# A fused attention and feed-forward block on one core: one layer-norm step a round later, and two evacuations in another order

## What was changed

`F_MOMENTS_AT` gives the rounds of the last group in which the mean and variance of the second and third feed-forward chunk are taken on VectorE (`moments`) and turned into inverse deviations on GpSimd (`inverse_deviations`). The third chunk's go from the seventh round (6) to the eighth (7). In the program of ScalarE, the copy of the attention output from PSUM (`values_out`) is put behind the evacuation of keys and queries in two rounds: the sixth of the first group and the seventh of the last. Nothing of what is computed changes.

```diff
-        F_MOMENTS_AT, F_NORMAL_AT = (3, 6), 4
+        F_MOMENTS_AT, F_NORMAL_AT = (3, 7), 4
...
                 else:
                     exponentials(n * 2, 2 * u)
-                if not (first and u < 3):
+                late_out = first and u == PAIRS - 3 or last and u == PAIRS - 2
+                if not (first and u < 3 or late_out):
                     values_out(n - 2, (u - 2) % PAIRS, False)
                 if not (last and u == PAIRS - 1 or first and u < 2):
                     evacuate(("k", *pair_after(it, u)))
                     evacuate(("q", *pair_after(it, u)))
+                if late_out:
+                    values_out(n - 2, (u - 2) % PAIRS, False)
```

## What the kernel has to compute

```python
def block(x):                       # x: (32, 256, 128)
    h = silu(layernorm(x) @ W1.T + b1) @ W2.T + b2
    q, k, v = split(h @ Wg.T + bg)  # 16 heads of 64
    dots = einsum('bhid,bhjd->bhij', q, k) * 64 ** -0.5
    dots = where(j >= i + 64, -inf, dots)
    o = einsum('bhij,bhjd->bhid', softmax(dots), v)
    x = x + o @ Wo.T + bo
    h = gelu(layernorm(x) @ fw1 + fb1, exact)   # 128 -> 512
    return x + h @ fw2 + fb2
```

## Baseline

| | before |
|---|---|
| time, median of 3 | 1141.55 us (1141.1 to 1141.56) |
| time of the profiled execution | 1141.13 us |
| its span in the trace | 1139.3 us |
| TensorE matmul busy | 1131.8 us (99%) |
| VectorE busy | 900.9 us (79%) |
| ScalarE busy | 1016.0 us (89%) |
| GpSimd busy | 856.4 us (75%) |
| TensorE share of the chain that ended last | 95% |

### Profiler output for the unedited kernel

How to read it: one execution, slowest core, us unless ns; L and a number is a source line. 1 busy time by engine, 2 the same in 40 slices (tenths; PEclk the granted TensorE clock), 3 DMA queues, 4 the chain that set the end, 5 groups by cost and what they waited for, 6 DMA issues and landing times.

```text
span 1139.3 us, 32975 instructions
## 1 busy us (share of the span) xinstructions
PE 1131.8 (99%) x9553; PEld 933.6 (82%) x9553; DVE 900.9 (79%) x3533; ACT 1016.0 (89%) x3076; POOL 856.4 (75%) x1695
## 2 busy tenths in 40 slices
PE   8999999999999999999999999999999999999998
PEld 7788888888888888888888888888888888887887
DVE  8878777788777778777787777777777787887996
ACT  7989898888989898888889888988899898989997
POOL 6997878778787878787887878788787878784220
PEclk9999999999999999999999999999999999999999
DMA  6200000000000000000000000000000000000112
GB/s 190 57 3 1 2 0 0 0 0 0 0 0 0 0 0 0 0 0 0 0 0 0 0 0 0 0 0 0 0 0 0 0 0 0 1 2 7 41 37 65
DMA packets 13122, 11.58 MB, mean 10 GB/s; under 512 B 672, under 2 KB 10400, under 8 KB 13088
## 3 DMA queue, kind: packets, MB, share of 16 engines
q1 hardware_dynamic: 13088, 11.16, 3.3%
HBM read 6.96 MB, written 4.19 MB: 10 GB/s over the span
## 4 chain that ended last, share of the span: by engine, by line
PE 95%; DVE 2%; ACT 2%; POOL 0%; issue 0%; DVEq 0%; POOLq 0%
PE bank L685 18%; PE bank L652 17%; PE bank L215 15%; PE bank L666 14%; PE bank L216 13%; PE bank L217 13%; PE bank L662 1%; ACT work L906 1%; DVE work L1143 1%; PE bank L582 1%; PE bank L693 1%; PE bank L617 1%; PE bank L717 1%; PE bank L801 0%; DVE k_lo L1114 0%
## 5 line engine op out<-in xcount | busy, mean ns | idle before, releaser
L906 ACT ACTIVATE work<-work,row_min 128x192 f32<-128x192 f32 (+1 forms) x1024 | 485.2, 479 | 103.6 <-DVE row_min L1143 102.8
L412 POOL TENSOR_SCALAR work<-work,inv_sum 128x256 f32<-128x256 f32 (+2 forms) x1024 | 435.9, 439 | 134.1 <-DVE inv_sum L1152 132.3
L1143 DVE CUSTOM_DVE_ANT_0 work<-bank,mask 128x192 f32<-128x192 f32 (+1 forms) x512 | 169.5, 387 | 78.3 <-PE bank L652 75.2
L685 PE MATMUL bank<-work,v 128*64 128x256 f32 (+1 forms) x2048 | 222.0, 359 | 0.0
L666 PE MATMUL bank<-ident,work 128*128 128x128 f32 x1536 | 202.5, 272 | 0.0
L906 ACT ACTIVATION_READ_ACCUMULATOR work<-work,row_min 128x1 f32 x1024 | 197.3, 193 | 0.0
L666 PEld LDWEIGHTS bank<-ident,work 128*128 128x128 f32 x1536 | 178.8, 140 | 15.1
L685 PEld LDWEIGHTS bank<-work,v 128*64 128x64 f32 x2048 | 135.7, 136 | 59.8 <-issue 0.7
L422 POOL TENSOR_TENSOR o_lo<-o_f,o_hi 128x512 fp32r<-128x512 f32 x128 | 165.7, 1295 | 10.7
L1143 DVE CUSTOM_DVE_ANT_0 work<-bank,mask_turned 128x192 f32<-128x192 f32 (+1 forms) x512 | 168.6, 385 | 0.0
L652 PE MATMUL bank<-k_hi,q_hi 64*128 64x192 f32 (+1 forms) x1024 | 156.6, 301 | 1.5 <-DVE q_lo L1114 0.7
(11 more groups left out here) (152 smaller groups left out, 2496.1 us busy)
## 6 DMA issues: line engine op xcount, KB each, us to landing
out<-x_all SPq DMA_DIRECT2D x15, 256.0 KB, 2.3
x_all<-in_wgt SPq DMA_DIRECT2D x2, 448.0 KB, 5.2
x_all<-in_wgt SPq DMA_DIRECT2D x2, 256.0 KB, 5.0
late_raw<-in_wot SPq DMA_DIRECT2D x1, 512.0 KB, 6.2
late_raw<-in_fw SPq DMA_DIRECT2D x2, 256.0 KB, 7.1
x_all<-in_x SPq DMA_DIRECT2D x2, 128.0 KB, 2.2
x_all<-in_x SPq DMA_DIRECT2D x1, 256.0 KB, 6.9
out<-x_all SPq DMA_DIRECT2D x2, 128.0 KB, 1.9
```

The costliest lines, as they stand in the source:

```text
L412: last = pool.tensor_scalar(a, a, scale, 1.0, ALU.mult, ALU.mult)
L685: last = pe.matmul(dst, v[:, 2 * b + j, head:head + HEAD_DIM], src, start=j == 0, stop=j == 1)
L906: last = act.activation(a, a, ACT.Exp, bias=row_min[:, s % 4, n:n + 1], scale=-1.0, accum_out=row_sum[:, s % 4, n:n + 1])
L1143: last = dve.tensor_tensor_reduce(out=probs[:, s % 4, PROBS_OFF[hd][i]:PROBS_OFF[hd][i] + KEYS[i]], in0=s_ps[s % 2][hd][:, M_OFF[i]:M_OFF[ ...
```

## Measured

About level: a run takes 0.14% more time than it did.

| | before | after |
|---|---|---|
| time, median of 20 | 1141.31 us (1141.03 to 1141.61) | 1142.84 us (1142.63 to 1143.21) |
| span of the profiled execution | 1139.3 us | 1141.1 us |
| TensorE matmul busy | 1131.8 us | 1132.4 us |
| GpSimd busy | 856.4 us | 860.1 us |

The change makes the kernel slower by 1.53 us, a ratio of 1.0014 with a 95% interval of 1.0008 to 1.0020. The median stays within 0.2%, but the fastest execution after is slower than the slowest before.

The account below looks back on a forecast made before the run. TensorE was taken to bound the kernel, busy 1131.8 of 1139.3 us. With 0 at the start and 1.1 us lost at the end, 1141.55 us became 1142.6 us, range 1140.7 to 1143.6 us.

Parts of the forecast that it names:

- The wait of the eighth round's scores closes, about 0.6 us gained: Last group: without the seventh round's moments, VectorE's copy comes about 0.7 us earlier, closing the scores' 0.58 us wait.
- The gain is not kept, as the transpose of the eighth round waits for GpSimd: Last group: the transpose, with 0.25 us of slack, starts about 1.1 us later, and the delay stays to the end.
- GpSimd brings none of its lead into the eighth round, since the reciprocals come no earlier: Last group: GpSimd's first normalisation starts on VectorE's reciprocals, no earlier, as the output copy stands 0.6 us before odd exponentials.
- The second normalisation ends about 1.3 us later, the transpose starts 1.1 us later: Last group's eighth round: deviations of about 1.3 us between GpSimd's normalisations delay the second and TensorE's transpose of its result.
- The time of 1142.6 us: Whole kernel: 1141.55 us plus 1.1 us lost at the end; within 0.2% of before given 92%.
- The first group's sixth round is worth nothing: Keys' high part starts up to 0.2 us earlier, but GpSimd is full and the next round's transpose starts no earlier.
- The rival, a relieved GpSimd that keeps the 0.6 us: GpSimd, relieved by 1.4 us in the seventh round, brings all that lead into the eighth: 1140.9 us; no chance stated.

## Review

### Why the prediction was right, and which term was too small

Main cause, shown: in the last group's eighth round the third chunk's deviations now stand on GpSimd between its two normalisations, and the transpose of TensorE that takes the second one's result had only 0.25 us of slack. The moved output copy adds to it, since the first normalisation starts later. With a multiplication in place of these deviations' pow, 0.82 us shorter, and no other edit, the kernel took 1141.94 us, 0.79 us over the kernel before (1141.15 us beside it) and not 1.53 us. With the deviations and moments moved and the output copy left in place it took 1142.03 us, 0.88 us over.

- **The wait of the eighth round's scores closes, about 0.6 us gained.** Right. The wait of 0.58 us is gone and the scores start 0.57 us earlier, counted, as all places here, from the start of the seventh round's scores. The forecast gave both parts of the change a share in it; it is the moments' move alone. With only that move the scores start as early, and with only the output copy's move the 0.58 us stay.
- **The gain is not kept, as the transpose of the eighth round waits for GpSimd.** Right: TensorE waits 0.54 and 0.62 us for GpSimd in the eighth round, and from there on its own work sets the end.
- **GpSimd brings none of its lead into the eighth round, since the reciprocals come no earlier.** Right in kind, but the reciprocals, taken to come at the same time, come later: the output copy now stands ahead of the seventh round's odd exponentials, and GpSimd's first normalisation starts 0.21 us later than before. This is the part the output copy plays. With the moments and deviations moved alone the first normalisation starts 0.36 us earlier than before, and the time is 0.88 us over before instead of 1.53. The output copy moved alone costs only 0.18 us, within the scatter: the first normalisation is 0.21 us later there too, and the transpose's 0.25 us of slack take it up. Put together with the deviations' move, nothing is left to take it up. So the two parts seem to cost more together (1.53 us) than one by one (0.88 + 0.18 = 1.06 us). The intervals of these times, 1 us to either side, don't show that, but the start of the transpose, in one trace of each, does: 1.59 us later with both, 1.01 and 0.05 us with one.
- **The second normalisation ends about 1.3 us later, the transpose starts 1.1 us later.** This is the term that was mis-sized. It ended 1.78 us later, the 0.06 us between the two traces taken off: 0.21 us of later start, 1.47 us for the deviations with the gaps around them, and 0.10 us of slightly longer instructions. The transpose started 1.59 us later and the time rose by 1.53 us, where 1.1 us were forecast. Of the 0.48 us by which the normalisation's delay was missed (1.78 against 1.3), 0.21 us are the later start that the forecast set at zero, 0.17 us the deviations, which cost 1.47 us and not 1.3, and 0.10 us the longer instructions.
- **The time of 1142.6 us.** It lies 0.24 us under the measured 1142.84, nearer than the forecast rise, 1.1 us against 1.53. Part of that is luck: the forecast started from 1141.55 us, the median of three executions, and the median of twenty is 1141.31.
- **The first group's sixth round is worth nothing.** Right. From that round's scores to those two rounds on are 15.19 us before (51.84 to 67.03) and 15.22 us after (51.67 to 66.89), and 15.25 us in the kernel with the output copy in its old place. GpSimd's normalisation in it, said to end at 64.66 us, is the first two of the six instructions that the row at 63.84 us merges; they end at 64.65 us. The scores in between start 0.13 us earlier in the stretch, and the second half of them then starts 1.11 us after the first half instead of 0.80.
- **The rival, a relieved GpSimd that keeps the 0.6 us.** It fell: GpSimd idles 0.70 us before the eighth round's first normalisation, waiting for the reciprocals.

The forecast did not see two things, both hidden behind GpSimd's waits. The first: with the output copy ahead of ScalarE's copies of the transposed probabilities, the second half of the scores waits, in the first group and in the last. In the last group it starts 1.11 us after the first half (1019.07 to 1020.18), against 0.79 us before and 0.80 us with the output copy in its old place. The profile puts the 0.15 us of idle time down to issue; ScalarE's copy of that half, which ends at 1019.92 us, is the last release before it. With the output copy moved alone the last group's halves stay 0.79 us apart, as the first half then still waits for VectorE. Over half of the 0.57 us gained at the scores was lost there. The second: VectorE's moments delay the low part `s_lo`, which had 0.80 us of slack, and with it TensorE falls 0.20 us behind the kernel before by the eighth round's values (1027.28 us against 1027.02, the 0.06 us taken off). So nothing of the gain was left when GpSimd's waits came, and they added the rest: 0.81 us behind at the output projection, 1.59 us at the transpose. With the multiplication in place of the pow the output projection does not wait and is 0.19 us behind, so this much of the change's loss would stay with GpSimd in time.

The Trainium skill, page "Perfetto Trace Analysis", section "Identifying the Most-Contended Engine", says to take the engine of the highest occupancy as the bottleneck, but not to judge TensorE by its matmul busy share. Occupancy did not point to this loss: GpSimd has 75% in the traces before and after, below ScalarE's 89%, and it decided the time by two waits of one round, so here the wait tells and not the occupancy.

### What to carry to other kernels

When work is moved from a round with a wait to a neighbouring one, look up on every engine it touches who waits for that engine's next result there, and how long the result lies before it is used: VectorE's result `s_lo` had 0.80 us here, GpSimd's normalisation 0.25 us, and the moved work takes about 1.4 us on either. An engine that is relieved in one round carries the lead on only if its next work does not wait for someone else; here the reciprocals decided. And a reordering that costs next to nothing alone can cost its full length once another change has used up the slack behind it: the output copy takes up 0.57 us of ScalarE's order (1017.57 to 1018.14 us), and its move put the transpose 0.05 us later alone and 0.58 us later on top of the other.

### What the runs showed of the hardware

In the eighth round of the last group VectorE's four instructions of the layer norm (`xn`, 128x128 each) took very different times. Beside GpSimd's parts of the output they took 2.44 us together, and later, with GpSimd idle, 1.11 us. VectorE after:

```profile
1027.58 2.44 DVE L1134 TENSOR_SCALAR xn<-x_all,mean_var,rstd 128x128 f32<-128x128 f32 x4
...
1044.35 1.11 DVE L1134 TENSOR_SCALAR xn<-x_all,mean_var,rstd 128x128 f32<-128x128 f32 x4
```

The third of the four alone took 1.29 us, by the same timeline cut closer, and it ended at 1029.58 us, 0.09 us after GpSimd's `o_lo` (1028.12 to 1029.49 us):

```profile
1028.29 1.29 DVE L1134 TENSOR_SCALAR xn<-x_all,mean_var,rstd 128x128 f32<-128x128 f32 x1
```

With the multiplication in place of the pow, where they met GpSimd's work at another point, the four took 2.91 us. The Trainium skill, page "SBUF — State Buffer", section "Who interferes with whom", says that such a VectorE instruction can need the SBUF port pair that it shares with GpSimd, and that whichever engine starts first holds it for its whole instruction. The trace agrees: GpSimd's `o_lo` started first, at 1028.12 us, and the long instruction, begun at 1028.29 us, ends just after it, where the median of all such instructions is 0.342 us. No run here took the two engines apart at this place, so the port as the cause is not shown by itself. In the change it costs nothing, since the copy behind these instructions (L1211) starts at 1031.38 us, and TensorE waits for GpSimd until 1031.79 us.
